# A cast adjacency laid out in 27 rows of 19 at a pitch of 20, and the masks computed from it

## The chip, the cores and the metric

The kernel runs on one core of a Trainium2 chip. The metric is the device time of one execution in microseconds (us). Before the change it is 803.4 us, the median of three runs (799.18, 803.40 and 803.89).

## The reference, cut to what matters

Two layers follow one another on `x`, 128 graphs of 128 nodes with 128 features, and `adj`, 128 x 128 x 128 integers. The first layer's four edge types pick one of four score matrices per entry:

```
h = layernorm(x)
e_k = leaky((h * a_k) @ h.T)                  # k = 0..3, one per edge type
alpha = e_0 where adj == 1, e_1 where adj == 2, e_2 where adj == 3, e_3 where adj == 4, else -max
x = x + sigmoid(alpha) @ h + bias
```

The second layer is a mixture of 16 experts: a gate picks the top two experts of each row of `layernorm(x)`, each computes `(silu(x w1) * (x w2)) w3`, and `x` gets their sum weighted by the gate. The changed lines belong to the first layer: the comparisons of `adj` with 1, 2, 3 and 4.

## The kernel before

The 128 graphs are worked on in 32 groups of 4 (`GB`). A group's tiles have 128 partitions and 4 x 128 = 512 columns. Each group goes through both layers' first halves (normalise, four score matmuls into `bE`, selection, output, gate), and its rows are then scattered to memory, sorted by expert. The experts' work is 271 tiles of 128 rows, some 8 of them per group and 47 tiles behind (`TLAG`), so that the first groups run alone and the last expert tiles run alone. Every engine's program is written out by hand: `walk` goes through the list `ORDER` (`FIRST_ORDER` for the first five groups), which names steps and the group, counted from the present one, for which each is done. Groups 10 to 27 are a hardware loop of two groups per turn.

The steps that matter here:

- **ADJ** (line 745, ScalarE): casts the group's adjacency, `adji` (int32, by a DMA of the SP queue), to `adjb` (bf16), one plain run of 512.
- **MASK** (lines 1078 and 1080, VectorE): from `adjb` it computes `pen` (fp32: 0 where the entry is 1, else -1e30) and three `mask` tiles (uint16: entry equal to 2, 3, 4). Each is a tensor_scalar with one source. The step is done for the next group near the end of a group's list.
- **CP0 to CP3** (lines 916 and 920, VectorE): `sel = e_0 + pen`, then three predicated copies with the masks; line 926 applies the leaky slope, with `sel` as both of its inputs.
- **F** (one per expert tile): on TensorE the transposes and products (lines 639, 643, 651, 662), on ScalarE lines 759, 763 (`sl`) and 767 (`yo`), on VectorE line 1090 (`hid`), and on GpSimd line 509, an indirect DMA that scatters the tile's rows (`expert_rows<-yo,xg`).
- **D0 to D3** (line 495, GpSimd): eight indirect DMAs per group that scatter its rows to their experts (`dispatched<-hx,slot`). SP's loads of the expert tiles (`xg<-dispatched`, line 424) wait until they have landed.

So GpSimd issues 16 indirect DMAs per group in the middle of the kernel, 8 of each kind, in a fixed order: F, F, ..., D0 to D3, F.

Of the kernel before, what the change touches and what calls it, by code (L numbers as in the profile page):

```python
# [6 lines left out]
G, P, D = 128, 128, 128  # L7
E, HID = 16, 256
KINDS = 4
GB = 4  # L10
GROUPS = G // GB
EPS = 1e-5
NEG = -1.0e30
# [10 lines left out]
ALONE = TLAG // TPG  # L24
# [4 lines left out]
LAST = TILES - (TPG * (GROUPS - 1) - (E - 1))  # L29
LIST = TILES + LAST  # L30
DEPTH = 4
WPARTS = 4
NO_LIST = 2

# [6 lines left out]
ALU = mybir.AluOpType  # L41
ACT = mybir.ActivationFunctionType
F32 = mybir.dt.float32
BF16 = mybir.dt.bfloat16
# [6 lines left out]
def build(nc, x, adj, a0, a1, a2, a3, bias, gate_w, gate_b, w12d, w3d, out):  # L51
# [3 lines left out]
    with ExitStack() as ctx:  # L55
        def sb(name, shape, dt=F32):
            return ctx.enter_context(nc.sbuf_tensor(name, shape, dt))
# [8 lines left out]
        xall = sb("xall", [P, G * D])  # L66
        w12 = sb("w12", [P, E * 2 * HID])
        w3s = sb("w3s", [P, E * 2 * D])
        adji = [sb(f"adji{b}", [P, GB * P], I32) for b in range(2)]
        adjb = sb("adjb", [P, GB * P], BF16)  # L70
        st = sb("st", [P, 2 * GB, 6])
        mv = sb("mv", [P, 2 * GB, 2])
        ve = sb("ve", [P, 2 * GB])
# [3 lines left out]
        hN = [sb(f"hN{b}", [P, GB * D]) for b in range(2)]  # L77
        hT = sb("hT", [P, GB * P])
        sc = sb("sc", [P, KINDS, GB * P])
        mask = sb("mask", [P, KINDS - 1, GB * P], U16)  # L80
        pen = sb("pen", [P, GB * P])
        sel_lk = sb("sel_lk", [P, 2 * GB * P])
        sel, lk = sel_lk[:, 0:GB * P], sel_lk[:, GB * P:2 * GB * P]
        al_h2T = sb("al_h2T", [P, 2 * GB * P])
# [211 lines left out]
        def entries(s, u):  # L296
# [2 lines left out]
                return TPG * (NO_LIST + 1) if u == NO_LIST else LAST  # L299
            return NEW  # L300

        def alone(s, u, own):

            return isinstance(s, int) and u < own
# [27 lines left out]
        def _(sp):  # L332
# [2 lines left out]
                             x[:, bass.ds(u * GB, GB), :]).then_inc(s_x[b], 16)  # L335

            def load_adj(u, b):
                sp.dma_start(adji[b][:, :].rearrange("p (g d) -> p g d", g=GB),
                             adj[:, bass.ds(u * GB, GB), :]).then_inc(s_adj[b], 16)

            held = []
# [104 lines left out]

        @block.gpsimd
        def _(pool):
            nc.gpsimd.memset(ident[:, :], 0.0).then_inc(s_c, 1)
            nc.gpsimd.memset(identb[:, :], 0.0).then_inc(s_c, 1)  # L450
            nc.gpsimd.memset(tri[:, :], 1.0).then_inc(s_c, 1)
            nc.gpsimd.memset(ones[:, :], 1.0).then_inc(s_c, 1)
            nc.gpsimd.memset(padx[:, :, :], 0.0).then_inc(s_c, 1)
            nc.gpsimd.memset(bias3[:, :], 0.0).then_inc(s_c, 1)
            nc.gpsimd.iota(ioe[:, :], pattern=[[1, E]], base=0, channel_multiplier=0,
                           allow_small_or_imprecise_dtypes=True).then_inc(s_c, 1)
            nc.gpsimd.iota(iop[:, :], pattern=[[0, 1]], base=0, channel_multiplier=1,
                           allow_small_or_imprecise_dtypes=True).then_inc(s_c, 1)
            nc.gpsimd.iota(run[:, :], pattern=[[CAP, E + 1]], base=0, channel_multiplier=0,
                           allow_small_or_imprecise_dtypes=True).then_inc(s_c, 1)  # L460
            nc.gpsimd.iota(full[1][:, :], pattern=[[CAP // P, E + 1]], base=0, channel_multiplier=0,
                           allow_small_or_imprecise_dtypes=True).then_inc(s_c, 1)
            nc.gpsimd.memset(one17[:, :], 1.0).then_inc(s_c, 1)
            nc.gpsimd.iota(tok[:, :].rearrange("p (u c g) -> p u c g", c=2, g=GB),
                           pattern=[[2 * P * GB, GROUPS], [1, 2], [2, GB]], base=0, channel_multiplier=2 * GB).then_inc(s_c, 1)
            nc.gpsimd.iota(padi[:, :], pattern=[[P, E]], base=2 * TOKENS, channel_multiplier=1).then_inc(s_c, 1)
            nc.gpsimd.memset(pown[:, :], 1.0).then_inc(s_c, 1)
            nc.gpsimd.iota(pskip[:, :], pattern=[[-P, E]], base=0, channel_multiplier=E,
                           allow_small_or_imprecise_dtypes=True).then_inc(s_c, 1)
            nc.gpsimd.iota(padi2[:, :], pattern=[[P, E]], base=2 * TOKENS + E * P, channel_multiplier=1).then_inc(s_c, 1)  # L470
            pool.wait_ge(s_c, 16)
            nc.gpsimd.affine_select(out=ident[:, :], in_=ident[:, :], compare_op=ALU.not_equal, fill=1.0,
                                    base=0, pattern=[[-1, P]], channel_multiplier=1).then_inc(s_c, 1)
            nc.gpsimd.affine_select(out=identb[:, :], in_=identb[:, :], compare_op=ALU.not_equal, fill=1.0,
                                    base=0, pattern=[[-1, P]], channel_multiplier=1).then_inc(s_c, 1)

            nc.gpsimd.affine_select(out=tri[:, :], in_=tri[:, :], compare_op=ALU.is_gt, fill=0.0,
                                    base=0, pattern=[[1, P]], channel_multiplier=-1).then_inc(s_c, 1)

            nc.gpsimd.affine_select(out=pown[:, :], in_=pown[:, :], compare_op=ALU.is_ge, fill=0.0,  # L480
                                    base=0, pattern=[[-(P // E), E]], channel_multiplier=1).then_inc(s_c, 1)
            pool.wait_ge(s_c, 20)
            nc.gpsimd.affine_select(out=pown[:, :], in_=pown[:, :], compare_op=ALU.is_ge, fill=0.0,
                                    base=P // E - 1, pattern=[[P // E, E]], channel_multiplier=-1).then_inc(s_c, 1)

            def body(step, s, b, c):
                u = s * 2 + b
                if step in ("D0", "D1", "D2", "D3"):
                    if step == "D0":

                        pool.wait_ge(s_hx, u + 1)
                        pool.wait_ge(s_gate, u + 1)
                        apart(pool)
                    for n in range(2 * int(step[1]), 2 * int(step[1]) + 2):
                        nc.gpsimd.indirect_dma_start(  # L495
                            out=xs[:, :], out_offset=bass.IndirectOffsetOnAxis(ap=slot[b][:, n:n + 1], axis=0),
                            in_=hx[b][:, n * ROW:(n + 1) * ROW], in_offset=None).then_inc((s_d0 if n < GB else s_d1)[b], 16)
                if step == "PADS" and isinstance(s, int) and u == GROUPS - 1:

                    pool.wait_ge(s_padi, 5)  # L500
                    nc.gpsimd.indirect_dma_start(
                        out=xs[:, :], out_offset=bass.IndirectOffsetOnAxis(ap=pslot[:, 0:1], axis=0),
                        in_=padx[:, :, :].rearrange("p e r -> p (e r)"), in_offset=None).then_inc(s_pads, 16)
                if step == "F" and has(s, c - DEPTH):

                    o = c - DEPTH
                    wait(pool, s_yo, tile(s, o) + 1)
                    apart(pool)
                    nc.gpsimd.indirect_dma_start(  # L509
                        out=y[:, :],  # L510
                        out_offset=bass.IndirectOffsetOnAxis(ap=xg[o % RING][:, D:D + 1].bitcast(U32), axis=0),
                        in_=yo[o % YRING][:, :], in_offset=None).then_inc(s_y[o % YRING], 16)

            program(pool, body)
# [1 line left out]

        @block.tensor
        def _(pe):
            pe.wait_ge(s_c, 21)
            pe.wait_ge(s_small, 16 * 7)  # L520

            def selected(s, u, n):
# [147 lines left out]
        def _(act):  # L670
# [26 lines left out]
            def body(step, s, b, c):  # L697
# [42 lines left out]
                if step == "ADJ":  # L740


                    act.wait_ge(s_adj[b], s * 16 + 16)
                    wait(act, s_mask, u)
                    nc.scalar.activation(adjb[:, :], adji[b][:, :], ACT.Copy).then_inc(s_adjb, 1)
                if step == "H2T":
                    wait(act, s_t2, u + 1)
                    wait(act, s_lg, u)
# [1 line left out]
                if step == "F":  # L750
# [18 lines left out]
                    if isinstance(s, int):  # L769
                        early_store(tile(s, c))  # L770

            body("ADJ", 0, 0, None)
            body("H1A", 0, 0, None)
            body("H1B", 0, 0, None)
# [18 lines left out]
        def _(dve):  # L793
# [115 lines left out]
            def select(s, b, k):  # L909
# [3 lines left out]
                if k == 0:  # L913
                    wait(dve, s_lk, u)
                    wait(dve, s_mask, u + 1)
                    v.tensor_tensor(sel, bE[:, 0, :], pen[:, :], ALU.add).then_inc(s_sel, 1)
                else:
                    wait(dve, s_sel, u * KINDS + k)
                    apart(dve)
                    v.copy_predicated(sel, mask[:, k - 1, :], bE[:, k % 2, :]).then_inc(s_sel, 1)  # L920
                yield
                if k == KINDS - 1:

# [105 lines left out]
            def body(step, s, b, c):  # L1029
# [45 lines left out]
                if step == "MASK":  # L1075
                    wait(dve, s_adjb, u + 1)
                    wait(dve, s_sel, u * KINDS)
                    v.tensor_scalar(pen[:, :], adjb[:, :], 1.0, NEG, ALU.not_equal, ALU.mult)
                    for k in range(1, KINDS):
                        last = v.tensor_single_scalar(mask[:, k - 1, :], adjb[:, :], float(k + 1), ALU.is_equal)  # L1080
                    last.then_inc(s_mask, 1)
                if step == "SLOT":
                    chains.append(places(s, b))
# [10 lines left out]
            def constants():  # L1094
# [2 lines left out]
                v.memset(taili[:, :], 0).then_inc(s_cv, 1)  # L1097
                yield

                dve.wait_ge(s_c, 21)  # L1100
                v.tensor_copy(padx[:, :, D:D + 1].bitcast(U32), padi[:, :]).then_inc(s_pad0, 1)
                yield
                dve.wait_ge(s_small, 16 * 7)
# [62 lines left out]
```

## Time and profile before

The profiled execution took 800.01 us, 798.2 us of it in the span from the first to the last instruction.

| | busy us | share of the span |
|---|---|---|
| TensorE, matmul | 698.0 | 87% |
| VectorE | 586.2 | 73% |
| ScalarE | 595.5 | 75% |
| GpSimd | 538.4 | 67% |
| GpSimd line 509, 271 indirect DMAs | 281.7 | mean 1039 ns |
| GpSimd line 495, 256 indirect DMAs | 249.8 | mean 976 ns |

The shares are averages over stages: groups alone (to about 100 us), groups with expert tiles (about 100 to 607 us), expert tiles alone (to about 767 us), and the sums of the experts' rows with the stores of the output, part of which lies inside the stage before. A start-to-start distance on one engine holds the instruction and the idle time behind it, and an instruction that is held by something shows it either as a longer duration or as idle time ahead of it.

### The profile page before, as it was taken

What the parts mean: (1) busy time and instruction counts of PE and PEld (TensorE: products, weight loads), DVE (VectorE), ACT (ScalarE), POOL (GpSimd) and SP (SyncE); (2) the same over time, 40 slices, a digit from 0 to 9 for tenths busy, and PEclk for the clock granted to TensorE, in tenths of its full rate; (3) what the DMA queues carried; (4) which work ended last, traced back from release to release, by engine and by line L of the source; (5) the groups of instructions that cost most, each with busy time, mean ns of one, the idle gap of its engine ahead of it and who ended that gap; (6) DMA issues with size and microseconds to landing.
All of it is one profiled execution on the core that took longest, in us unless ns stands there. A gap on an engine that the chain in (4) does not pass through costs nothing.

```text
span 798.2 us, 23336 instructions
## 1 busy us (share of the span) xinstructions
PE 698.0 (87%) x4707; PEld 547.2 (69%) x4740; DVE 586.2 (73%) x2815; ACT 595.5 (75%) x1426; POOL 538.4 (67%) x553
## 2 busy tenths in 40 slices
PE   4767799999999999999999999999999987499920
PEld 3666677877777777777777777777777655266610
DVE  6798988888888777787887788887787643066636
ACT  4666688888888888888888888888888655277720
POOL 2045567777777777777777777777777777657630
PEclk9898999999999999999999999999999999799965
DMA  5741333333333333333323333333322222599959
GB/s 142 298 160 64 95 95 105 104 105 105 108 103 103 103 99 102 100 102 98 104 84 100 96 102 100 105 103 104 91 81 79 81 78 81 167 293 329 310 180 357
DMA packets 78751, 104.06 MB, mean 130 GB/s; under 512 B 15856, under 2 KB 52720, under 8 KB 78048
## 3 DMA queue, kind: packets, MB, share of 16 engines
q1 hardware_dynamic: 57072, 59.06, 25.4%
q0 software_dynamic: 17008, 35.90, 12.5%
q10 hardware_dynamic: 4608, 8.39, 2.8%
q8 instruction: 24, 0.39, 0.2%
q14 instruction: 39, 0.32, 0.1%
HBM read 57.97 MB, written 45.32 MB: 129 GB/s over the span
## 4 chain that ended last, share of the span: by engine, by line
PE 43%; issue 18%; POOL 16%; DMA 13%; DVE 6%; SPq 2%; ACT 2%; POOLq 0%; DVEq 0%; ACTq 0%
PE bH L651 15%; POOL dispatched L495 10%; PE bO L662 8%; POOL expert_rows L509 5%; PE bE L545 5%; DMA dispatched<-hx,slot 5%; DMA xg<-dispatched 4%; PE bXH L643 4%; PE bXH L639 3%; PE bE L561 3%; PE bR L581 2%; DMA al_h2T<-expert_rows 2%; SPq L422 1%; DVE sel_lk L920 1%; PE bO L561 1%
## 5 line engine op out<-in xcount | busy, mean ns | idle before, releaser
L509 POOL DMA_INDIRECT expert_rows<-yo,xg x271 | 281.7, 1039 | 98.1 <-issue 77.0
L495 POOL DMA_INDIRECT dispatched<-hx,slot x256 | 249.8, 976 | 130.0 <-issue 84.4
L651 PE MATMUL bH<-w,xh 128*128 x542 | 280.2, 599 | 0.3 <-issue 0.3
L662 PEld LDWEIGHTS bO<-w3s,xh 128*128 128x128 f32 x1084 | 163.5, 192 | 134.6 <-issue 133.1
L1090 DVE TENSOR_TENSOR hid<-sl,bH 128x256 f32<-128x256 f32 x271 | 112.2, 415 | 107.5 <-ACT sl L763 97.0
L662 PE MATMUL bO<-w3s,xh 128*128 x1084 | 166.7, 277 | 2.1 <-ACT yo L767 1.6
L763 ACT ACTIVATE sl<-bH 128x256 f32<-128x256 f32 x271 | 103.6, 382 | 70.0 <-PE bH L651 66.9
L759 ACT ACTIVATE xh<-bXH 128x384 f32<-128x384 f32 (+1 forms) x274 | 132.1, 482 | 27.6 <-PE bXH L643 21.0
L545 PE MATMUL bE<-sc,hT 128*128 128x128 f32 x1024 | 139.1, 282 | 8.5 <-ACT sc L690 4.0
L545 PEld LDWEIGHTS bE<-sc,hT 128*128 128x128 f32 x1024 | 128.4, 198 | 11.6 <-issue 6.1
L767 ACT ACTIVATE yo<-bO,xg 128x128 f32<-128x128 f32 x271 | 99.5, 367 | 28.5 <-DMA expert_rows<-yo,xg 7.8
L639 PE MATMUL bXH<-ident,xg 128*128 128x128 f32 x271 | 78.9, 291 | 32.2 <-DMA xg<-dispatched 30.9
L643 PE MATMUL bXH<-ident,hid 128*128 128x128 f32 x542 | 104.3, 274 | 0.2 <-DVE hid L1090 0.2
L920 DVE COPY_PREDICATED sel_lk<-mask,bE 128x512 f32<-128x512 uint16 x96 | 70.2, 731 | 20.8 <-PE bE L545 16.7
L651 PEld LDWEIGHTS bH<-w,xh 128*128 128x128 f32 x542 | 82.6, 193 | 0.7 <-issue 0.5
L690 ACT ACTIVATE sc<-bT,acol 128x512 f32<-128x512 f32 x128 | 82.6, 685 | 0.0
L643 PEld LDWEIGHTS bXH<-ident,hid 128*128 128x128 f32 x542 | 68.5, 142 | 0.4 <-DVE hid L1090 0.4
L639 PEld LDWEIGHTS bXH<-ident,xg 128*128 128x128 f32 x271 | 40.8, 151 | 39.2 <-issue 29.7
L812 DVE BATCH_NORM_STATS2 st<-xall 128x6 f32 (+1 forms) x256 | 58.9, 278 | 9.5 <-DMA xall<-in_x 4.8
L694 ACT ACTIVATE hx<-xall,nmr,rs 128x128 f32 (+1 forms) x128 | 55.7, 484 | 13.1 <-DVE nmr L855 9.6
L694 ACT ACTIVATE hN<-xall,nmr,rs 128x128 f32 (+1 forms) x128 | 55.5, 485 | 2.9 <-DVE nmr L855 2.9
L581 PEld LDWEIGHTS bR<-gw,al_h2T 128*128 128x128 f32 x256 | 31.1, 192 | 1.0 <-issue 1.0
(124 smaller groups left out, 827.6 us busy)
## 6 DMA issues: line engine op xcount, KB each, us to landing
xg<-dispatched SPq DMA_DIRECT2D x271, 65.0 KB
xall<-in_x SPq DMA_DIRECT2D x32, 256.0 KB
adji<-in_adj_t SPq DMA_DIRECT2D x32, 256.0 KB
sc<-expert_rows SPq DMA_DIRECT2D x16, 512.0 KB
out_x<-xall ACTq DMA_DIRECT2D x32, 256.0 KB, 5.1
expert_rows<-yo,xg POOLq DMA_INDIRECT x271, 2.2
w<-in_w SPq DMA_DIRECT2D x4, 1024.0 KB, 6.9
dispatched<-hx,slot POOLq DMA_INDIRECT x256, 2.3
```

The costliest lines, as they stand in the source:

```text
L495: nc.gpsimd.indirect_dma_start(out=xs[:, :], out_offset=bass.IndirectOffsetOnAxis(ap=slot[b][:, n:n + 1], axis=0), in_=hx[b][:, n * ROW:(n ...
L509: nc.gpsimd.indirect_dma_start(out=y[:, :], out_offset=bass.IndirectOffsetOnAxis(ap=xg[o % RING][:, D:D + 1].bitcast(U32), axis=0), in_=yo ...
L545: last = nc.tensor.matmul(bE[:, k % 2, g * P:(g + 1) * P], hT[:, g * P:(g + 1) * P], sc[:, k, g * P:(g + 1) * P], start=True, stop=True)
L639: last = nc.tensor.transpose(bXH[:, 0:P], xg[x_ % RING][:, 0:D], ident[:, :])
L643: last = nc.tensor.transpose(bXH[:, (1 + h) * P:(2 + h) * P], hid[t_ % 2][:, h * P:(h + 1) * P], ident[:, :])
L651: nc.tensor.matmul(bH[h_ % 2][:, :], xh[h_ % 2][:, 0:P], w12[:, bass.ds(e * (2 * HID), 2 * HID)], start=True, stop=True).then_inc(s_hp, 1)
L662: last = nc.tensor.matmul(bO[:, 0:D], xh[(c - 1) % 2][:, (1 + h) * P:(2 + h) * P], w3s[:, bass.ds(e * (2 * D) + h * D, D)], start=(h == 0) ...
L694: return nc.scalar.activation(into, xall[:, bass.ds(u * (GB * D) + g * D, D)], ACT.Identity, bias=nmr[:, n:n + 1], scale=rs[:, n:n + 1])
L759: nc.scalar.activation(xh[c % 2][:, lo:hi], bXH[:, lo:hi], ACT.Copy).then_inc(s_xh, 1)
L763: nc.scalar.activation(sl[h_ % 2][:, :], bH[h_ % 2][:, 0:HID], ACT.Silu).then_inc(s_sl, 1)
L767: nc.scalar.activation(yo[o_ % YRING][:, :], bO[:, 0:D], ACT.Copy, scale=xg[o_ % RING][:, D + 1:D + 2]).then_inc(s_yo, 1)
L1090: v.tensor_tensor(hid[h_ % 2][:, :], sl[h_ % 2][:, :], bH[h_ % 2][:, HID:2 * HID], ALU.mult).then_inc(s_hid, 1)
```

## The change

The tiles `adji` get one column more (513 = 27 x 19, a zero that GpSimd writes once at the start), and `adjb` becomes 27 rows of 20 columns, of which 19 are used. From group 6 on ADJ casts into that pitched form, and MASK reads it as 27 rows of 19 and writes `pen` and each `mask` as one plain run of 513. For groups 0 to 5 (`alone(s, u, ALONE + 1)`) all stays a plain run of 512, in the first 512 columns of the same tiles. The selection reads the first 512 columns, as before. No step changes its place in any engine's order. The counts of the semaphore `s_c` rise by two for the two new memsets, and ScalarE waits for them ahead of its first cast.

```
+RUNS, RUN = 27, 19
...
-        adji = [sb(f"adji{b}", [P, GB * P], I32) for b in range(2)]
-        adjb = sb("adjb", [P, GB * P], BF16)
+        adji = [sb(f"adji{b}", [P, RUNS * RUN], I32) for b in range(2)]
+        adjb = sb("adjb", [P, RUNS * (RUN + 1)], BF16)
...
-        mask = sb("mask", [P, KINDS - 1, GB * P], U16)
-        pen = sb("pen", [P, GB * P])
+        mask = sb("mask", [P, KINDS - 1, RUNS * RUN + 1], U16)
+        pen = sb("pen", [P, RUNS * RUN])
...
+        def cast_of(s, u):
+
+            return adjb[:, 0:GB * P] if alone(s, u, ALONE + 1) else adjb[:, :].rearrange("p (a n) -> p a n", n=RUN + 1)[:, :, 0:RUN]
...
+            for b in range(2):
+                nc.gpsimd.memset(adji[b][:, GB * P:RUNS * RUN], 0).then_inc(s_c, 1)
             nc.gpsimd.memset(ident[:, :], 0.0).then_inc(s_c, 1)
...
-                    nc.scalar.activation(adjb[:, :], adji[b][:, :], ACT.Copy).then_inc(s_adjb, 1)
+                    nc.scalar.activation(cast_of(s, u), adji[b][:, 0:GB * P] if alone(s, u, ALONE + 1) else adji[b][:, :].rearrange("p (a n) -> p a n", n=RUN), ACT.Copy).then_inc(s_adjb, 1)
...
+            act.wait_ge(s_c, 2)
             body("ADJ", 0, 0, None)
...
-                    v.tensor_scalar(pen[:, :], adjb[:, :], 1.0, NEG, ALU.not_equal, ALU.mult)
+
+                    n = GB * P if alone(s, u, ALONE + 1) else RUNS * RUN
+                    v.tensor_scalar(pen[:, 0:n], cast_of(s, u), 1.0, NEG, ALU.not_equal, ALU.mult)
                     for k in range(1, KINDS):
-                        last = v.tensor_single_scalar(mask[:, k - 1, :], adjb[:, :], float(k + 1), ALU.is_equal)
+                        last = v.tensor_single_scalar(mask[:, k - 1, 0:n], cast_of(s, u), float(k + 1), ALU.is_equal)
                     last.then_inc(s_mask, 1)
```

## Rows read from the trace of the kernel before

**Rows 1.** Instruction groups on GpSimd, 313 to 543 us: count | busy us, mean ns | idle before
```profile
L509 POOL DMA_INDIRECT expert_rows<-yo,xg x89 | 92.3, 1037 | 27.2 <-issue 21.1 <-DVEq L985 3.4 <-ACT yo L767 2.7
L495 POOL DMA_INDIRECT dispatched<-hx,slot x88 | 85.2, 968 | 26.8 <-issue 26.8
```

**Rows 2.** All starts of `pen`: duration min/median/max ns, first and last start us
```profile
L1078 DVE TENSOR_SCALAR pen<-adjb x12: 406/407/408, 312.9 to 543.2; 128x512 f32<-128x512 bf16 x12
L1078 DVE TENSOR_SCALAR pen<-adjb x25: 406/407/437, 109.3 to 605.8; 128x512 f32<-128x512 bf16 x25
```

**Rows 3.** Timeline at one mask step: start us, us, engine, line [idle before]
```profile
396.79 1.47 POOL L509 DMA_INDIRECT expert_rows<-yo,xg  x1 [0.30 <-issue]
397.13 0.41 DVE L1078 TENSOR_SCALAR pen<-adjb 128x512 f32<-128x512 bf16 x1
397.46 0.68 DVE L1080 TENSOR_SCALAR mask<-adjb 128x512 uint16<-128x512 bf16 x3
```

**Rows 4.** The chain of waits, and TensorE's timeline where it joins: start us, us, what
```profile
411.31 2.27 DMA dispatched<-hx,slot
416.57 0.33 PE L639 MATMUL bXH<-ident,xg 128*128 128x128 f32 x1 [0.67 <-DMA xg<-dispatched]
```

**Rows 5.** Timeline of GpSimd: its first wait after 107.9 us
```profile
695.86 0.97 POOL L509 DMA_INDIRECT expert_rows<-yo,xg  x1 [0.93 <-ACT yo L767]
```

**Rows 6.** Busy time by stretch: us, then PE, PEld, DVE, ACT, POOL; clock, DMA, GB/s
```profile
129.60:250.40 120.80, 120.11 (x839) 95.20 (x844) 99.52 (x511) 105.24 (x258) 92.76 (x93) 1.00 0.33 99
```

**Rows 7.** Instruction groups on GpSimd, 107.9 to 606.8 us
```profile
L509 POOL DMA_INDIRECT expert_rows<-yo,xg x189 | 195.9, 1037 | 57.7 <-issue 48.5 <-DVEq L985 4.6 <-ACT yo L767 4.6
L495 POOL DMA_INDIRECT dispatched<-hx,slot x192 | 187.1, 974 | 58.5 <-issue 55.5 <-ACT yo L767 3.1
```

**Rows 8.** Timeline: VectorE instructions at one column per cycle, and GpSimd's beside them
```profile
408.97 1.60 DVE L920 COPY_PREDICATED sel_lk<-mask,bE 128x512 f32<-128x512 uint16 x2
410.04 0.97 POOL L495 DMA_INDIRECT dispatched<-hx,slot  x1 [0.30 <-issue]
...
184.86 0.69 DVE L926 SCALAR_TENSOR_TENSOR sel_lk<-sel_lk 128x512 f32<-128x512 f32 x1
185.07 1.32 POOL L509 DMA_INDIRECT expert_rows<-yo,xg  x1 [0.31 <-issue]
...
412.58 0.97 POOL L509 DMA_INDIRECT expert_rows<-yo,xg  x1 [0.31 <-issue]
412.91 0.69 DVE L926 SCALAR_TENSOR_TENSOR sel_lk<-sel_lk 128x512 f32<-128x512 f32 x1
...
720.88 0.69 DVE L1007 TENSOR_TENSOR xall<-xall,sel_lk 128x512 f32<-128x512 f32 x1
721.02 1.38 POOL L509 DMA_INDIRECT expert_rows<-yo,xg  x1 [0.61 <-issue]
```

**Rows 9.** Instruction groups of the whole span: count | busy us, mean ns | idle before
```profile
L1080 DVE TENSOR_SCALAR mask<-adjb 128x512 uint16<-128x512 bf16 x96 | 21.8, 276 | 0.0
L926 DVE SCALAR_TENSOR_TENSOR sel_lk<-sel_lk 128x512 f32<-128x512 f32 x32 | 22.1, 692 | 0.2
L719 ACT ACTIVATE hx<-hx 128x512 f32<-128x512 f32 x32 | 20.3, 634 | 0.0
L739 ACT ACTIVATE al_h2T<-al_h2T 128x512 f32<-128x512 f32 x32 | 20.2, 630 | 1.0
```

**Rows 10.** Timeline behind the same mask step, VectorE and its first reader
```profile
398.93 0.20 DVE L902 CAST tiles<-bR 1x46 f32 x1 [0.59 <-PE bR L588]
399.72 0.39 DVE L1090 TENSOR_TENSOR hid<-sl,bH 128x256 f32<-128x256 f32 x1
401.80 0.38 PE L643 MATMUL bXH<-ident,hid 128*128 128x128 f32 x2
```

**Rows 11.** Timeline at the start: a memset of one column, and the first cast
```profile
0.30 0.10 POOL L1156 MEMSET const-float32-0.0<- 128x1 f32 x1 [0.30 <-issue]
4.31 0.63 ACT L745 ACTIVATE adjb<-adji 128x512 bf16<-128x512 int32 x1 [2.22 <-DMA adji<-in_adj_t]
```

More of the change, by code:

```diff
@@ L337, in load_adj @@
             def load_adj(u, b):
-                sp.dma_start(adji[b][:, :].rearrange("p (g d) -> p g d", g=GB),
+                sp.dma_start(adji[b][:, 0:GB * P].rearrange("p (g d) -> p g d", g=GB),
                              adj[:, bass.ds(u * GB, GB), :]).then_inc(s_adj[b], 16)
@@ L470, in _ @@
             nc.gpsimd.iota(padi2[:, :], pattern=[[P, E]], base=2 * TOKENS + E * P, channel_multiplier=1).then_inc(s_c, 1)
-            pool.wait_ge(s_c, 16)
+            pool.wait_ge(s_c, 18)
             nc.gpsimd.affine_select(out=ident[:, :], in_=ident[:, :], compare_op=ALU.not_equal, fill=1.0,
@@ L481, in _ @@
                                     base=0, pattern=[[-(P // E), E]], channel_multiplier=1).then_inc(s_c, 1)
-            pool.wait_ge(s_c, 20)
+            pool.wait_ge(s_c, 22)
             nc.gpsimd.affine_select(out=pown[:, :], in_=pown[:, :], compare_op=ALU.is_ge, fill=0.0,
@@ L518, in _ @@
         def _(pe):
-            pe.wait_ge(s_c, 21)
+            pe.wait_ge(s_c, 23)
             pe.wait_ge(s_small, 16 * 7)
@@ L915, in select @@
                     wait(dve, s_mask, u + 1)
-                    v.tensor_tensor(sel, bE[:, 0, :], pen[:, :], ALU.add).then_inc(s_sel, 1)
+                    v.tensor_tensor(sel, bE[:, 0, :], pen[:, 0:GB * P], ALU.add).then_inc(s_sel, 1)
                 else:
@@ L919, in select @@
                     apart(dve)
-                    v.copy_predicated(sel, mask[:, k - 1, :], bE[:, k % 2, :]).then_inc(s_sel, 1)
+                    v.copy_predicated(sel, mask[:, k - 1, 0:GB * P], bE[:, k % 2, :]).then_inc(s_sel, 1)
                 yield
@@ L1098, in constants @@
                 yield
-                dve.wait_ge(s_c, 21)
+                dve.wait_ge(s_c, 23)
                 v.tensor_copy(padx[:, :, D:D + 1].bitcast(U32), padi[:, :]).then_inc(s_pad0, 1)
```

## The prediction

> **What bounds the kernel now.** The page's shares point at TensorE (87% busy), so I read the chain of waits first, to see who releases it. In the middle of the span the chain goes round once per group: GpSimd's eight scatters of a group, the landing of the last one (2.27 us), the load of the first expert tile from what was scattered, and only then TensorE, which stood idle 0.67 us for that load [rows 4]. TensorE follows GpSimd there.
>
> The next view is GpSimd's own instructions, grouped. From 313 to 543 us there are 177 indirect DMAs with 27.2 + 26.8 us of idle time, 0.305 us ahead of each, almost all of it "issue": GpSimd waits for nobody, it issues as fast as it can [rows 1]. The mean gap is the same from 107.9 to 606.8 us [rows 7], and the first real wait comes at 695.86 us, for ScalarE (0.93 us) [rows 5]. "67% busy" is therefore misleading: with its fixed gaps GpSimd is full for 588 us. An undisturbed DMA costs 0.968 + 0.305 = 1.273 us, sixteen of them 20.37 us per group.
>
> The starts of `pen` show how long a group takes: (543.2 - 312.9) / 11 = 20.94 us [rows 2]. What lies between 20.37 and 20.94 is in the first group of rows: the scatters of line 495 take 968 ns in the mean, those of line 509 1037. The timeline shows why: at 396.79 one DMA takes 1.47 us, not 0.97, and `pen` and the three masks run inside it, from 397.13 to 398.14; it ends 0.12 us behind them [rows 3]. The MASK step holds GpSimd, which is full. From 313 to 543 us this costs (1037 - 968) ns x 89 = 6.1 us in 12 steps, 0.51 us per group [rows 1, 2].
>
> TensorE is close behind. From 129.6 to 250.4 us it was busy 120.11 of 120.80 us, six groups at 20.13 us [rows 6]: GpSimd fell back there without holding it yet. So below 20.13 us per group nothing is to be had.
>
> **What the change removes.** If the strided forms stop holding GpSimd, each of the 25 steps from 109.3 us on gives back its stall. From 107.9 to 606.8 us all lengthening is (1037 - 968) x 189 + (974 - 968) x 192 ns = 14.2 us [rows 1, 7]. Four of these DMAs are held by something else, the longest at 185.07 by 0.35 us [rows 8], about 0.9 us together; 13.3 us remain. As GpSimd has no gap in which they could vanish until 695.86 us, the rest of the span should move forward by as much.
>
> Why should the new form not hold it? 512 fp32 columns take 692 ns on line 926, but `pen` takes 407 and a mask 276 [rows 9, 2]: the MASK step runs in a faster form than the plain one. The plain pace with one input in SBUF does not hold GpSimd: two copies of line 920 run from 408.97 to 410.57, and the DMA that starts inside them, at 410.04, takes its 0.97 us [rows 8]. So a MASK step pushed back to the plain pace should hold nothing; no row shows the strided form itself. The Trainium skill (Vector Engine (DVE) Microarchitecture Reference, § 5.1) says when it is pushed back: VectorE takes its two-port forms only where the outermost counts of source and destination are both even or equal, and 27 rows against one run of 513 are neither. By that page `pen` would take one element per cycle and a mask two, a pair never spanning two source rows, so 513 and 270 cycles at 0.96 GHz; with the 0.14 us that 276 and 407 ns leave beside 128 and 256 cycles that is 0.67 and 0.42 us, an estimate, 0.70 us more per step.
>
> **What it adds.** VectorE's four instructions get longer. Bounds from rows: nothing, if all stays; up to 692 ns each at one element per cycle, 4 x 0.692 - 0.407 - 3 x 0.276 = 1.53 us per step [rows 2, 9]. I take `pen` at 0.69 and a mask at 0.41, the nearest row between the ends (`pen` as it is): 0.28 + 3 x 0.13 = 0.68 us per group. What hides it: right behind the masks VectorE waits 0.59 us for TensorE, and the next result that TensorE reads, `hid` at 399.72, is done at 400.11 and read at 401.80 [rows 10]. That covers 0.59 + 1.69 = 2.28 us where GpSimd leads, and 1.69 us where TensorE is full and that wait may be missing. Without this cover 0.68 us would cost 25 x 0.68 = 17 us, more than the change can bring. Queued behind the masks on VectorE are the tile list (line 902), statistics and `hid`; the first two are due later than `hid`.
>
> ScalarE's cast writes 27 runs instead of one. The one row with short runs on both sides (line 719, 4 runs) takes 634 ns against 630 for a plain one (line 739) [rows 9]: 1 ns per run, 0.03 us, lost in ScalarE's waits; nothing is the lower end. The two memsets (0.10 us each) run while ScalarE waits for its first adjacency until 4.31 us [rows 11]; what GpSimd does behind them can come 0.2 us later once, and I take nothing for it.
>
> **What comes back.** Line 926 has two inputs in SBUF, and it holds GpSimd too: at 185.07 a DMA that starts while it runs takes 1.32 us, at 412.58 one that starts 0.33 us ahead of it takes 0.97, and line 1007 does the same at 721.02 (1.38) [rows 8]. With line 926 reaching 0.48 us into the DMA the cost was 0.35, with line 1007 reaching 0.55 it was 0.41: the reach less 0.13. Now the stall of the masks sets where in GpSimd's rhythm line 926 falls (0.33 us behind a start, out of harm). Without it GpSimd is 0.51 us earlier: a DMA would start at 413.34, line 926 would run until 413.60, reach 0.26 and cost 0.13 us. Over all positions in a rhythm of 1.273 us the mean is 0.56^2 / 2 / 1.273 = 0.12 us as well. I charge 25 x 0.125 = 3.1 us less the 0.9 that it costs now, 2.2 us. The first group of the saturated stretch may also get its gate late by up to 0.68 us, once; I take half.
>
> **The sum.** 13.3 - 2.2 - 0.3 = 10.8 us. TensorE's limit allows more: the 24 groups from 109.3 to 605.8 us took 496.5 us [rows 2], at 20.13 they take 483.1, so up to 13.4. From the profiled execution, 800.0 us, this gives 789.2; the median of the three runs lies 3.4 us above it (two runs near 803.5, one at 799.2), which gives 803.4 - 10.8 = 792.6. I forecast the middle, **791.0 us**, 1.5% below the median.
>
> **The rivals.**
> - *Another VectorE instruction takes the masks' place.* For: line 926 costs up to 0.69 - 0.13 = 0.56 us where it falls badly, and the rhythm repeats per group, so it could fall badly in each; against: TensorE's pace and GpSimd's differ by 0.24 us per group, which moves the position on. Price: at 0.33 us per group it takes 25 x 0.33 = 8.3 us of the 13.3 and leaves 5.0: 791.0 + 10.8 - 5.0 = **797**. The Trainium skill (SBUF — State Buffer, § Who interferes with whom) has the same: a VectorE instruction with two SBUF inputs contends with a GpSimd instruction that reads SBUF, and whichever comes second waits.
> - *The new form holds GpSimd as before.* Then the stalls stay near 0.51 us, VectorE's part is covered, and the time is **803**, no change. For: no row here shows the strided form. Against: a form that is faster than the plain one has to take several columns at once, and rows of 19 leave one over in each.
> - *VectorE becomes late, slower.* It decides where the added time passes the cover: 1.69 us plus the 0.56 us between 20.69 (496.5 / 24) and 20.13, so from 2.25 us per step, (2.25 + 1.24) / 4 = 0.87 us per instruction. One element per cycle gives 0.69. At 1.0 us each (a price for each row's start) the step grows by 2.8 us, groups take 20.13 + 1.1 = 21.2 us, 24 x 0.5 = 13 us more: **816**. The Trainium skill (VectorE: DVE Perf Modes, § Rules for kernel authors) asks for dense 16-bit data just to get the four-at-a-time pace that is given up here; the rule is right for a VectorE that bounds, and here it was busy 99.52 of 120.80 us [rows 6].
>
> **How the numbers follow.** The forecast's case (8 to 14 us gained) 0.65; another instruction in the masks' place 0.18; no change 0.08; slower 0.09. The range reaches from the full 14.2 us off the profiled execution, 785.8, less a little, to the no-change case: **785 to 803**; outside are the slower case and some of the ends, 0.17. The forecast's own range is 786 to 795. A measurement of this kernel tells about 1% (8 us) from no change. Faster by more than that: 0.65 and a little of the first rival, 0.67; within 1%: 0.24; slower: 0.09.
>
> **What would show it.** Right: `pen` near 0.69 us and masks between 0.28 and 0.69 us in groups 6 to 31; no GpSimd DMA of 1.4 us beside them, and line 509's mean near 0.975 us from 313 to 543 us; starts of `pen` 20.4 to 20.5 us apart; GpSimd without waits to about 685 us; TensorE's wait for the first tile of a group shorter than 0.67 us. Wrong: DMAs lengthened at line 926 in every group; mask instructions over 0.87 us; TensorE's transposes (line 643) waiting for `hid`; GpSimd waiting for ScalarE or for the gate in the middle of the span, which would mean that TensorE's own pace, not GpSimd's, had become the bound earlier than 20.13 us says.

## The result and the profile after

The changed kernel takes 791.2 us, the median of six runs (786.9 to 792.9), beside 802.8 us for the kernel before in the same session: a ratio of 0.9866 [0.9829, 0.9903], 1.3% faster. The forecast was 791.0. The profiled execution took 788.6 us, 786.8 of them in the span; that of before took 800.0 and 798.2.

First the masks themselves. The starts of `pen` from 107 to 600 us and of the masks in the whole span (count: duration min/median/max ns, first and last start us, forms):

```profile
L1088 DVE TENSOR_SCALAR pen<-adjb x25: 669/670/670, 109.3 to 594.8; 128x513 f32<-128x513 bf16 x25
L1090 DVE TENSOR_SCALAR mask<-adjb x96: 285/415/417, 14.1 to 596.1; 128x513 uint16<-128x513 bf16 x78, 128x512 uint16<-128x512 bf16 x18
```

`pen` went from 407 to 670 ns and a mask from 276 to 415 [rows 2, 9]: 0.26 + 3 x 0.14 = 0.68 us more per group. Now one mask step in the timeline (start us, us, engine, line, idle before), with the GpSimd transfers on either side of it:

```profile
391.17 0.96 POOL L516 DMA_INDIRECT expert_rows<-yo,xg  x1 [0.30 <-issue]
391.73 0.67 DVE L1088 TENSOR_SCALAR pen<-adjb 128x513 f32<-128x513 bf16 x1
392.32 1.10 DVE L1090 TENSOR_SCALAR mask<-adjb 128x513 uint16<-128x513 bf16 x3
392.44 0.97 POOL L516 DMA_INDIRECT expert_rows<-yo,xg  x1 [0.31 <-issue]
393.55 0.18 DVE L910 CAST tiles<-bR 1x46 f32 x1
394.30 0.39 DVE L1100 TENSOR_TENSOR hid<-sl,bH 128x256 f32<-128x256 f32 x1
```

Two transfers run beside `pen` and the masks and take 0.96 and 0.97 us, where one took 1.47 before [rows 3]. What that is worth is read from GpSimd's instruction groups (count | busy us, mean ns | idle before), for before and after, each up to the first real wait. First the kernel before, 107.9 to 695 us:

```profile
L509 POOL DMA_INDIRECT expert_rows<-yo,xg x225 | 230.8, 1026 | 68.6 <-issue 58.6 <-ACT yo L767 5.2 <-DVEq L985 4.9
L495 POOL DMA_INDIRECT dispatched<-hx,slot x224 | 218.2, 974 | 68.3 <-issue 63.7 <-ACT yo L767 4.6
```

Then the changed kernel, 107.9 to 684 us, and the wait that ends the stretch, from the timeline:

```profile
L516 POOL DMA_INDIRECT expert_rows<-yo,xg x225 | 220.3, 979 | 68.6 <-issue 59.8 <-ACT yo L774 5.5 <-DVEq L993 3.4
L502 POOL DMA_INDIRECT dispatched<-hx,slot x224 | 216.9, 968 | 68.3 <-issue 62.2 <-ACT yo L774 6.1
```

```profile
684.25 0.97 POOL L516 DMA_INDIRECT expert_rows<-yo,xg  x1 [1.04 <-ACT yo L774]
```

The same 449 transfers stand in both stretches with the same 136.9 us of gaps, so GpSimd is unbroken in both. Their busy time fell by 10.5 + 1.3 = 11.8 us. The first real wait, at the same transfer of the program, came 695.86 - 684.25 = 11.6 us earlier [rows 5], and the span ended 11.4 us earlier. To within 0.2 us the gain is the shorter transfers.

Through most of the groups TensorE no longer follows GpSimd. The windows of the changed kernel (us, then PE, PEld, DVE, ACT, POOL; clock, DMA, GB/s):

```profile
129.00:250.40 121.40, 121.40 (x853) 96.44 (x853) 102.62 (x513) 106.24 (x262) 92.43 (x96) 1.00 0.37 105
313.00:543.00 230.00, 229.19 (x1604) 181.50 (x1603) 194.44 (x982) 199.77 (x487) 175.39 (x180) 1.00 0.36 103
596.00:684.00 88.00, 68.57 (x407) 49.43 (x405) 39.08 (x206) 48.54 (x121) 66.48 (x69) 0.90 0.31 95
```

From 313 to 543 us TensorE is busy 229.19 of 230 us and starts a group every 20.2 us ((533.7 - 331.2) / 10 by the starts of `pen`). GpSimd falls a little further behind it with each group. From 491 us on TensorE waits again for the first expert tile of a group, four times up to 594 us, 0.27 to 0.50 us each:

```profile
491.00 0.33 PE L646 MATMUL bXH<-ident,xg 128*128 128x128 f32 x1 [0.47 <-DMA xg<-dispatched]
```

The starts of `pen` are 20.17 us apart from 109.3 to 472.4 us and 20.43 from 492.6 to 594.8. After 596 us, when the groups are through, TensorE has only 68.57 us of work in 88 and waits for scattered rows, up to 9.06 us at a time, because the remaining scatters are still GpSimd's to issue. GpSimd still sets the end; it has 11.6 us less to do. The page's chain of waits shows the same split, first by engine for the whole span:

```profile
PE 62%; POOL 10%; issue 9%; DMA 4%; DVE 2%; SPq 0%; POOLq 0%; ACT 0%; DVEq 0%
```

TensorE's share is 62% where it was 43%, and the wait for the first expert tile [rows 4] is gone from the groups up to 486 us. A chain can name one engine only where two run without a gap beside each other: from 107 to about 486 us it goes through TensorE, and GpSimd is just as full there; from there to 547 us it goes through GpSimd's transfers. Which of the two counts was tested (GpSimd's part below).

### The profile page after: what moved, and what is told of

The parts are those of the page before. It is cut to its first block, busy times and chain, and to the rows that moved or that the text cites. A ratio compares the mean times of both kernels' runs of the same rounds, so it can differ in the third digit from the quotient of the medians.

```text
span 786.8 us, 23371 instructions
## 1 busy us (share of the span) xinstructions
PE 700.7 (89%) x4739; PEld 546.4 (69%) x4740; DVE 597.2 (76%) x2815; ACT 591.7 (75%) x1426; POOL 525.5 (67%) x555
## 4 chain that ended last, share of the span: by engine, by line
PE 62%; POOL 10%; issue 9%; DMA 4%; DVE 2%; SPq 0%; POOLq 0%; ACT 0%; DVEq 0%
PE bH L658 22%; PE bO L669 12%; PE bE L552 10%; PE bXH L650 6%; POOL expert_rows L516 5%; POOL dispatched L502 4%; PE bXH L646 4%; PE bE L568 2%; PE bR L588 2%; DMA al_h2T<-expert_rows 1%; PE bT L540 1%; PE bE L580 1%; DMA xg<-dispatched 1%; DMA sel_lk<-expert_rows 1%; DMA expert_rows<-yo,xg 1%
## 5 line engine op out<-in xcount | busy, mean ns | idle before, releaser
L516 POOL DMA_INDIRECT expert_rows<-yo,xg x271 | 270.4, 998 | 100.4 <-issue 76.3
L701 ACT ACTIVATE hx<-xall,nmr,rs 128x128 f32 (+1 forms) x128 | 55.7, 483 | 11.6 <-DVE nmr L863 10.0
L1090 DVE TENSOR_SCALAR mask<-adjb 128x513 uint16<-128x513 bf16 (+1 forms) x96 | 32.7, 392 | 0.0
```

The costliest lines, as they stand in the source:

```text
L516: nc.gpsimd.indirect_dma_start(out=y[:, :], out_offset=bass.IndirectOffsetOnAxis(ap=xg[o % RING][:, D:D + 1].bitcast(U32), axis=0), in_=yo ...
L701: return nc.scalar.activation(into, xall[:, bass.ds(u * (GB * D) + g * D, D)], ACT.Identity, bias=nmr[:, n:n + 1], scale=rs[:, n:n + 1])
```

## The experiments

Each kernel is the changed one with the edit shown, unless it says otherwise. Ratios are to the kernel before, timed on the same chip.

**Even counts: strided, but 26 rows of 20.** Is it the stride, or the counts?

```
-RUNS, RUN = 27, 19
+RUNS, RUN, PITCH = 26, 20, 24
...
```

> The changed kernel with 26 rows of 20 at a pitch of 24 in place of 27 rows of 19 at a pitch of 20: still strided, but the outermost counts (26 and 520) are both even. Theory (the mismatched odd counts take VectorE out of the forms that hold GpSimd): the four instructions are fast again, pen near 0.41 us and a mask near 0.28 us, one GpSimd DMA per group lengthens to about 1.4 to 1.5 us, and the time returns to 800 to 804 us. Rival (reading short strided rows is what frees GpSimd, whatever their count): pen and masks stay longer than 0.41 us, no DMA is lengthened beside them, 788 to 793 us.

Measured: 803.6 us, ratio 0.9990 [0.9962, 1.0018]. The groups of VectorE, and the timeline at a mask step:

```profile
L1088 DVE TENSOR_SCALAR pen<-adjb 128x520 f32<-128x520 bf16 x26 | 10.7, 413 | 0.0
L1090 DVE TENSOR_SCALAR mask<-adjb 128x520 uint16<-128x520 bf16 x78 | 17.9, 280 | 0.0
```

```profile
398.42 1.49 POOL L516 DMA_INDIRECT expert_rows<-yo,xg  x1 [0.30 <-issue]
398.76 0.41 DVE L1088 TENSOR_SCALAR pen<-adjb 128x520 f32<-128x520 bf16 x1
399.10 0.69 DVE L1090 TENSOR_SCALAR mask<-adjb 128x520 uint16<-128x520 bf16 x3
```

The instructions are as fast as the flat ones, and the transfer is held for 1.49 us. A pitched layout by itself gains nothing.

**Odd counts, but no pitch: one run of 513 to one of 513.**

```
-            return ... adjb[:, :].rearrange("p (a n) -> p a n", n=RUN + 1)[:, :, 0:RUN]
+            return ... adjb[:, 0:RUNS * RUN]
...
```

> The changed kernel with the cast left as one plain run of 513, read as a plain run of 513 and written as one: odd, but equal on both sides. Theory (what decides is that source and destination can't be split alike; equal odd counts can): pen near 0.41 us, masks near 0.28 us, GpSimd held once per group, 800 to 804 us. Rival (an odd count is enough): pen near 0.67 us, masks 0.41 us or more, nothing held, 788 to 793 us.

Measured: 804.2 us, ratio 1.0006 [0.9971, 1.0041].

```profile
L1088 DVE TENSOR_SCALAR pen<-adjb 128x513 f32<-128x513 bf16 x26 | 10.7, 411 | 0.0
L1090 DVE TENSOR_SCALAR mask<-adjb 128x513 uint16<-128x513 bf16 x78 | 17.8, 279 | 0.0
```

Odd and equal stays fast, and it holds GpSimd. So the odd count alone does not do it either; 27 rows of 19 into one run of 513 does. No run has even counts with rows of odd length, so the unequal counts and the odd length of the rows are not told apart. The two runs and the change agree with the rule that the prediction quotes from the Trainium skill (Vector Engine (DVE) Microarchitecture Reference, § 5.1): even on both sides or equal keeps the faster forms. The estimates that the prediction works out by it, 0.67 and 0.42 us, stand beside 670 and 415 ns.

**The MASK step twice, in the kernel before.** If the masks hold GpSimd, twice the masks must hold it twice as long.

```
-                    v.tensor_scalar(pen[:, :], adjb[:, :], 1.0, NEG, ALU.not_equal, ALU.mult)
...
+                    for p_, m_ in ((pen, mask),) if isinstance(s, int) and u < ALONE + 1 else ((pen2, mask2), (pen, mask)):
+                        v.tensor_scalar(p_[:, :], adjb[:, :], 1.0, NEG, ALU.not_equal, ALU.mult)
...
```

> The kernel before, with the four instructions of each MASK step from group 6 on issued twice (the first time into spare tiles that nobody reads). Theory (each microsecond in which the fast forms hold GpSimd is lost one for one): each step holds GpSimd for up to 1.0 us longer; 26 x 0.7 to 1.0 us more, 818 to 830 us, with DMAs of about 2.2 to 2.5 us beside the masks. Rival (the stall is hidden, and the change gained in another way): VectorE's 1.0 us is covered, 800 to 806 us.

Measured: 829.1 us, ratio 1.0306 [1.0259, 1.0352]. One step in the timeline:

```profile
413.28 2.42 POOL L511 DMA_INDIRECT expert_rows<-yo,xg  x1 [0.30 <-issue]
413.63 0.41 DVE L1081 TENSOR_SCALAR pen<-adjb 128x512 f32<-128x512 bf16 x1
413.96 0.68 DVE L1083 TENSOR_SCALAR mask<-adjb 128x512 uint16<-128x512 bf16 x3
414.57 0.41 DVE L1081 TENSOR_SCALAR pen<-adjb 128x512 f32<-128x512 bf16 x1
414.90 0.68 DVE L1083 TENSOR_SCALAR mask<-adjb 128x512 uint16<-128x512 bf16 x3
```

The second set runs from 414.57 to 415.58, and the transfer ends 0.12 us behind it, as it does behind a single set [rows 3]: 0.95 us more than 1.47. The whole kernel lost 25.2 us against the 803.9 of before beside it, which is 26 times 0.97. In the kernel before, a us that a mask step holds GpSimd is a us of the end.

**The MASK step twice, in the changed kernel.** The same doubling where nothing is held shows how much VectorE time is covered.

```
-                    v.tensor_scalar(pen[:, 0:n], cast_of(s, u), 1.0, NEG, ALU.not_equal, ALU.mult)
...
+                    for p_, m_ in ((pen, mask),) if alone(s, u, ALONE + 1) else ((pen2, mask2), (pen, mask)):
+                        v.tensor_scalar(p_[:, 0:n], cast_of(s, u), 1.0, NEG, ALU.not_equal, ALU.mult)
...
```

> The changed kernel with the four instructions of each pitched MASK step issued twice (the first time into spare tiles). VectorE gets 1.9 us more per group and GpSimd is not held. By the prediction's cover (1.69 us where TensorE is full, of which the change used 0.69): 2.6 us against the kernel before, about 0.9 us past the cover, TensorE waits for hid and groups take 20.7 to 21.1 us: 800 to 810 us. Rival (VectorE's work is hidden as long as it is not full, here 94%): 789 to 794 us, and TensorE's transposes wait for nobody.

Measured: 803.4 us, ratio 1.0014 [0.9983, 1.0045], so 12.2 us above the changed kernel; spread over 24 groups that is 0.51 us in each for 1.62 us of VectorE. The groups start 20.82 us apart ((592.3 - 113.4) / 23 by the starts of `pen`), 0.65 more than TensorE's 20.17 in the changed kernel. Waits from 313 to 543 us (engine, line waited for: us in total, times, longest us), and TensorE's timeline at one of them:

```profile
POOL expert_rows L518 <- DVEq L995: 7.2, 11, 1.1
PE bR L590 <- DVE tiles L912: 3.6, 11, 0.6
```

```profile
409.09 1.04 PE L590 MATMUL bR<-gw,al_h2T 128*128 128x16 f32 x8 [0.39 <-DVE tiles L912]
```

No transfer was held beside the masks. What comes late is the tile list that VectorE writes behind the masks: TensorE's gate product (line 590 there) waits for it in each group, and GpSimd then waits for the gate (DVEq L995, VectorE's signal for it). The transposes do not wait for `hid`.

**One `pen` more, in the changed kernel.** A smaller addition, 0.60 us from start to start, into a tile that nothing reads; the changed kernel ran again beside it.

```
+                    if not alone(s, u, ALONE + 1):
+                        v.tensor_scalar(pen2[:, 0:n], cast_of(s, u), 1.0, NEG, ALU.not_equal, ALU.mult)
```

> The changed kernel with a second pen instruction of the same pitched form per group from group 6 on, into a tile that nothing reads: 26 more instructions, by the 669 ns of the pen that stands there some 0.65 to 0.7 us of VectorE per group. Theory (a little more of VectorE than the change adds still lies beside TensorE; from the doubled masks, where about 0.5 of 1.62 us per group came through, some 1.1 us were hidden): the same as the changed kernel, 0 to 2 us over it. Rival (each us that VectorE gets costs in proportion, 12.2 us for 1.62 us per group): 5 us over it, and TensorE waiting for the tile list in most groups.

> The changed kernel once more, as it is, so that the two kernels beside it are compared with it on one chip. Both theories: 786 to 793 us, 1.2 to 1.6% below the kernel before.

Measured: 788.5 us (787.8 to 790.3) with the extra `pen`, 790.4 us (788.7 to 792.6) without; ratios 0.9833 [0.9793, 0.9872] and 0.9850 [0.9808, 0.9891]. The addition cost nothing that can be measured; TensorE waits nowhere for the tile list. So 0.68 + 0.60 = 1.28 us per group more than before is covered, and 0.68 + 1.62 = 2.30 is not: by the 0.51 us that came through at the end, the cover is about 2.30 - 0.51 = 1.8 us, and by the 0.65 us in the starts about 1.65. Both are estimates.

**GpSimd delayed, in the changed kernel.** A memset per group on GpSimd (512 columns, 547 ns) ahead of a transfer, into a tile that nothing reads.

```
+                    if step == "D3" and not alone(s, u, ALONE + 1):
...
+                        nc.gpsimd.memset(fill[:, :], 0.0).then_inc(s_fill, 1)
```

> The changed kernel with one GpSimd memset of a spare tile of 512 fp32 columns (about 0.5 us) behind each group's last scatter from group 6 on; it touches nothing that anyone reads. Theory (GpSimd's unbroken stretch up to 684 us still sets the end): 26 times about 0.5 us, plus an issue gap where it is not hidden, come back: 801 to 812 us. Rival (with TensorE busy 229.2 of 230 us from 313 to 543 us, TensorE is the bound now): the memsets fit beside it, 790 to 795 us.

Measured: 803.7 us, ratio 1.0012 [0.9978, 1.0046]. The timeline of GpSimd and VectorE's line 940 (934 in the changed kernel) at one memset, and TensorE's waits from 313 to 543 us:

```profile
389.21 0.97 POOL L504 DMA_INDIRECT dispatched<-hx,slot  x1 [0.30 <-issue]
390.17 0.55 POOL L510 MEMSET fill<- 128x512 f32 x1
390.70 0.69 DVE L940 SCALAR_TENSOR_TENSOR sel_lk<-sel_lk 128x512 f32<-128x512 f32 x1
390.88 1.36 POOL L522 DMA_INDIRECT expert_rows<-yo,xg  x1 [0.17 <-issue]
```

```profile
PE bXH L652 <- DMA xg<-dispatched: 8.5, 11, 1.1
```

The next transfer starts 0.70 us behind the last one instead of 0.30, 0.4 us per group or 10.4 us for 26, and all of the gain, 12.5 us, is lost. The rest fits what the shift of GpSimd does besides: line 940 now lengthens a transfer, as the one of 1.36 us here, in 19 of 25 groups, where line 934 did so in 8, and from 313 to 543 us the scatters take 1002 ns in the mean instead of 980. TensorE, "full" in the changed kernel, waits for the scattered rows in every group again, as in [rows 4]. GpSimd still sets the end.

**Line 934 with one input.** The leaky slope as 0.2 x `sel` from one input, over 3 rows of 169 at a pitch of 170.

```
-                    v.scalar_tensor_tensor(lk, sel, 0.2, sel, ALU.mult, ALU.max).then_inc(s_lk, 1)
+                    v.tensor_single_scalar(lk[:, 0:507], sel[:, 0:510].rearrange("p (a n) -> p a n", n=170)[:, :, 0:169], 0.2, ALU.mult).then_inc(s_lk, 1)
...
+                v.memset(lk[:, 507:], 0.0)
```

> The changed kernel with the leaky slope's instruction (line 934) replaced by one with a single input, 0.2 times sel, as 3 rows of 169 at a pitch of 170 written to one run of 507: the maximum is left out, so other values flow on. Theory (two inputs in SBUF hold GpSimd at its start): no lengthened DMA between 107 and 684 us but those under 1.05 us, 2.5 us of stalls less, 785 to 790 us. Rival (the lengthened DMAs beside line 934 have another cause): the same DMAs of 1.3 to 1.5 us every fourth group, 788 to 793 us.

Measured: 821.2 us, ratio 1.0227 [1.0187, 1.0267], a miss by 30 us. Without the maximum other values flow on, and what the kernel sums early depends on the data. Here the sums come at the end: in the chain of waits (start us, us, what) the loads of the experts' rows follow one another, seven of them from 761.73 to 814.72 (the changed kernel has two in its chain):

```profile
761.73 7.52 DMA al_h2T<-expert_rows
...
808.98 5.74 DMA al_h2T<-expert_rows
```

The total says nothing on the question; the stretch ahead of it does. From 313 to 543 us the scatters take 967 ns in the mean, and the first wait comes at 682.02 us, 2.2 us ahead of the changed kernel's:

```profile
L516 POOL DMA_INDIRECT expert_rows<-yo,xg x88 | 85.1, 967 | 26.8 <-issue 23.8 <-ACT yo L774 1.8 <-DVEq L993 1.2
```

**The same question as a pair with equal values.** Both kernels copy `sel` over those 3 rows of 169 (the last five columns stay zero), one as max(1.0 x `sel`, `sel`) with two inputs, the other as 1.0 x `sel` with one; in both the sums come at the end.

```
+ (two)  v.scalar_tensor_tensor(lk[:, 0:507], sel..., 1.0, sel..., ALU.mult, ALU.max)
+ (one)  v.tensor_single_scalar(lk[:, 0:507], sel..., 1.0, ALU.mult)
```

> The changed kernel with the instruction that follows the selected rows (0.2 times and the maximum of the same tile) put as max(1.0*sel, sel) over 3 rows of 169 at a pitch of 170 into a plain run of 507: two inputs from SBUF as before. The slope is left out and the last five columns of lk are zero from the start, so other values flow on, the same as in copy_one; the pair is to be compared with each other only, since the early sums are decided from the data. Theory: GpSimd's transfers beside it in every fourth group take 1.1 to 1.5 us as in the changed kernel. Rival (the instruction's inputs don't matter): no difference to copy_one.

> As copy_two, but with 1.0*sel from one input, over the same rows into the same run: the same values. Theory (two inputs from SBUF are what holds GpSimd): no transfer above 1.1 us beside it in the stage of the expert tiles, and 2 to 3 us less than copy_two. Rival: transfers and time as in copy_two.

Measured: 825.8 us (824.0 to 827.1) with two inputs, 820.8 us (818.8 to 823.7) with one; ratios 1.0301 [1.0252, 1.0350] and 1.0241 [1.0190, 1.0292]. GpSimd's timeline beside the instruction in the first, then the scatters from 107 to 682 us in the first and in the second:

```profile
227.60 1.42 POOL L516 DMA_INDIRECT expert_rows<-yo,xg  x1 [0.30 <-issue]
```

```profile
L516 POOL DMA_INDIRECT expert_rows<-yo,xg x225 | 219.8, 977 | 71.4 <-issue 61.0 <-ACT yo L774 6.1 <-DVEq L993 4.2
```

```profile
L516 POOL DMA_INDIRECT expert_rows<-yo,xg x227 | 219.5, 967 | 71.4 <-issue 59.8 <-ACT yo L774 8.0 <-DVEq L993 3.6
```

The instruction itself lasts 687 and 680 ns, practically the same, and the second input alone costs 10 ns in the mean of 225 scatters, 2.3 us; with one input no scatter takes over 1.1 us. Twelve of the scatters start while line 934 runs with one input, and each takes 0.96 or 0.97 us, as this one does:

```profile
387.16 0.68 DVE L934 TENSOR_SCALAR sel_lk<-sel_lk 128x507 f32<-128x507 f32 x1
387.21 0.97 POOL L516 DMA_INDIRECT expert_rows<-yo,xg  x1 [0.30 <-issue]
```

With two inputs, those that start 0.06 to 0.48 us behind its start take 1.05 to 1.47 us. The medians differ by 5.0 us, 2.7 more than the 2.3. The profiled executions differ by 3.9 us. Of these, 1.5 us are there at the `pen` of group 7 (111.40 and 109.92 us): from 92 to 98 us the granted clock was 0.50 in the first and 1.00 in the second, as between the two executions in the last section. By GpSimd's first wait (685.63 and 681.88 us) it is 3.75 us, so 2.3 came in between, as much as the scatters make.

**The first six groups pitched too.**

```
-            return adjb[:, 0:GB * P] if alone(s, u, ALONE + 1) else adjb[:, :]...
+            return adjb[:, 0:GB * P] if alone(s, u, 0) else adjb[:, :]...
...
```

> The changed kernel with groups 0 to 5 in the pitched form too. Theory (the gain comes from a GpSimd without gaps; before 107 us it has gaps, and there VectorE's own chain leads): the six steps get 0.69 us longer each and partly show, 0 to 4 us more than the changed kernel, 790 to 796 us, with the first pen of group 6 up to 4 us later than 91.1 us. Rival (what is gained is the same per step everywhere): up to 3 us less, 786 to 790 us.

> The changed kernel with the pitched layout for the first six groups also, once more, with more rounds and beside the changed kernel. Theory (masks off the port gain nothing where VectorE's masks and pen themselves start the chain of groups 0 to 5, and pen and masks take 0.68 us longer per group there): 0 to 4 us slower than the changed kernel. Rival (the first groups too are paced by GpSimd and its held transfers): 1 to 3 us faster.

Measured: 793.7 us, ratio 0.9864 [0.9808, 0.9920], in the first session, which is the changed kernel's own ratio; 793.4 us (791.9 to 795.4), ratio 0.9892 [0.9852, 0.9932], in the second, 3.0 us over the changed kernel beside it. The medians lean to the side of the theory and the intervals overlap. It is no gain; whether it is a loss is open.

## Why the prediction came out as it did

- **GpSimd as the bound, and the stall of the MASK step as what the change removes: right.** 14.2 us of lengthening were read up to 606.8 us, 13.3 of them put down to the masks. Up to the first real wait the transfers' time fell by 11.8 us, masks hold nothing any more, and the doubled masks and the memset show the price on either side of the change.
- **The pushed-back form: right, in place and size.** `pen` 0.69 and masks 0.41 us were taken, 0.670 and 0.415 came; 0.68 us more per group was the estimate and the measurement. The two layouts that keep the faster form (even, or equal) gain nothing, which rules out the pitch as such.
- **What comes back: right in mechanism, a little too dear.** The charge for line 926 (now 934) was 3.1 us in all. The transfers from 107 to 684 us are lengthened by (979 - 968) ns x 225 = 2.5 us, and only beside line 934. They do not fall evenly, as the mean over all positions assumed: up to 468 us it is one transfer in each fourth group, five in all, that takes 1.3 to 1.5 us, and from 529 us on three more take 1.05 to 1.14. The timeline of VectorE and GpSimd at one of them:

```profile
386.80 0.69 DVE L934 SCALAR_TENSOR_TENSOR sel_lk<-sel_lk 128x512 f32<-128x512 f32 x1
386.86 1.47 POOL L516 DMA_INDIRECT expert_rows<-yo,xg  x1 [0.30 <-issue]
```

  Line 934 reaches 0.63 us into the transfer, which costs 0.50: the reach less 0.13, as read before.
- **The cover: right in size, wrong in who is served first.** The prediction said of what is queued behind the masks: "the first two are due later than `hid`". That step failed. With the masks doubled the tile list is late, for TensorE's gate product, and `hid` is not. The cover was put at 1.69 to 2.28 us from `hid`; about 1.65 to 1.8 came out, with the list as what ends it. At 0.68 us per group the error had no price.
- **The gate late once, 0.3 us: 0.08 at most.** GpSimd's unbroken run starts at 108.07 us after and 107.99 before.
- **The starts of `pen`, "20.4 to 20.5 us apart": right only from about 490 us on.** They are 20.17 us apart from 109.3 to 472.4 us and 20.43 from 492.6 to 594.8. The prediction took the pace of all groups to be GpSimd's own 20.37 us and a little. Up to 491 us GpSimd's lag does not reach TensorE, which sets the starts at its own pace. The same was to be seen ahead of the change from 129.6 to 250.4 us [rows 6]; without the stalls that stretch lasts longer. What GpSimd has left to issue is paid after 596 us. The sum did not hang on it, since it was made on GpSimd.
- **The sum.** 13.3 - 2.2 - 0.3 = 10.8 us was forecast, 11.4 came between the profiled executions. 789.2 us stood for the profile, 788.6 came; 791.0 for the median, 791.2 came. That the last two agree so closely is luck: 791.0 is the middle of 789.2 and 792.6, and the six runs lie between 786.9 and 792.9. The firmer agreement is GpSimd's 13.3 - 2.2 = 11.1 us against 11.8.
- **The rivals.** Line 934 takes the masks' place in 8 of 25 groups only. That this hangs on where it falls is seen with the memset, where it does so in 19. The Trainium skill (SBUF — State Buffer, § Who interferes with whom) has a VectorE instruction with two SBUF inputs contend with a GpSimd instruction that reads SBUF; the copied pair, 977 and 967 ns, agrees. That the new form holds as before is ruled out by the 0.97 us beside it, and VectorE becomes late from about 1.65 to 1.8 us per group on (the estimates above), not at 0.68.

## What to carry to other kernels

Where GpSimd issues transfers without a gap, look for the VectorE instructions beside its longest ones: a slower instruction that leaves GpSimd alone can be worth more than a fast one, as long as VectorE's extra time lies beside something else, and a doubled instruction shows in one run how much of that there is. An engine that reads 67% busy can set the end while one beside it reads 99%: delay each by a known amount and see how much of each delay arrives at the end.

## What had not been expected of the hardware

- **The second input of an instruction as the cause.** The prediction took it from the rows of lines 926 and 1007; the pair of copies shows it. Line 934 with one input and practically the same length leaves GpSimd alone; with two it holds a transfer that starts while it runs. An exception is the transfer at 205.13 us of the changed kernel, which starts 0.03 us behind line 934: it takes its 0.97 us, and line 934 takes 0.75 instead of 0.69. In the tail line 1015 (1007 before), with two inputs, lengthens about every second transfer, to 1.39 us at most, before and after alike.
- **A scatter of 3 to 4 us between executions of one kernel.** Most of it stands in the trace at the clock granted to TensorE when the expert tiles begin. Windows of two executions of the changed kernel, the first of 788.6 and the second of 791.9 us (columns as above):

```profile
92.00:98.00 6.00, 6.00 (x37) 4.51 (x38) 5.74 (x34) 5.37 (x11) 4.59 (x5) 1.00 0.44 114
```

```profile
92.00:98.00 6.00, 6.00 (x21) 4.29 (x20) 3.91 (x24) 2.76 (x7) 4.47 (x6) 0.50 0.47 106
```

  At 1.00 (2.4 GHz) 37 matmuls fall in these 6 us, at 0.50 (1.2 GHz) 21, and the step from group 6 to 7 took 18.2 us in the one and 21.8 in the other, so that group 7's `pen` starts at 109.34 and at 111.88 us, 2.5 of the 3.3 us between the two. Why the clock rises earlier in one execution was not tested.
